# A transformer attention stage: projection fills spread over all steps of a group, the rank product three steps later, and two scaled copies moved from VectorE to ScalarE

**Trace summary.** How to read it: one execution, slowest core, us unless ns; L and a number is a source line. 1 busy time by engine, 2 the same in 40 slices (tenths; PEclk the granted TensorE clock), 3 DMA queues, 4 the chain that set the end, 5 groups by cost and what they waited for, 6 DMA issues and landing times.

```text
span 1414.2 us, 25976 instructions
## 1 busy us (share of the span) xinstructions
PE 1239.7 (88%) x8965; PEld 1125.0 (80%) x8965; DVE 763.0 (54%) x2145; ACT 475.0 (34%) x1083; POOL 461.5 (33%) x579
## 2 busy tenths in 40 slices
PE   2677999999999999999999999989881699999991
PEld 1566888888988888888888888878771689999991
DVE  4386264674574575557547446565553345555554
ACT  0343543543242344234234234223220323333330
POOL 5540232432362263254235235235253011121110
PEclk9877996996696697689669669666755899999996
DMA  8401000000000000000000000000004831111128
GB/s 175 86 27 44 9 1 1 10 2 9 13 14 9 11 16 9 9 16 11 1 16 11 9 3 16 9 4 15 9 18 102 189 102 42 39 39 42 39 66 240
DMA packets 62965, 52.58 MB, mean 37 GB/s; under 512 B 29071, under 2 KB 57220, under 8 KB 62869
## 3 DMA queue, kind: packets, MB, share of 16 engines
q1 hardware_dynamic: 42003, 35.90, 10.2%
q0 software_dynamic: 11024, 12.83, 3.4%
q10 hardware_dynamic: 9842, 2.57, 0.9%
HBM read 32.69 MB, written 18.48 MB: 36 GB/s over the span
## 4 chain that ended last, share of the span: by engine, by line
PE 70%; DVE 14%; DMA 6%; issue 4%; ACT 2%; POOL 2%; ACTq 1%; DVEq 0%; SPq 0%; POOLq 0%
PE bank L1372 13%; PE bank L1443 8%; PE s_pair L1546 8%; PE bank L1479 7%; PE bank L1558 6%; PE bank L1429 6%; PE bank L1490 5%; PE s_pair L1416 3%; PE s_pair L1412 3%; PE bank L1494 2%; DMA y_d<-y_row,xt 2%; PE bank L1513 1%; DVE score L1148 1%; DMA xt<-xs_d 1%; DVE txt_h L1005 1%
## 5 line engine op out<-in xcount | busy, mean ns | idle before, releaser
L729 POOL TENSOR_TENSOR score<-score,smax 96x384 f32<-96x384 f32 x192 | 160.8, 838 | 407.4 <-DVE smax L1151 406.3
L1443 PE MATMUL bank<-v,eT 96*96 96x65 f32 (+1 forms) x1536 | 190.7, 268 | 0.6 <-ACT eT L868 0.6
L1443 PEld LDWEIGHTS bank<-v,eT 96*96 96x96 f32 x1536 | 184.1, 201 | 2.9 <-ACT eT L868 0.9
L868 ACT COPY eT<-bank 96x384 f32<-96x384 f32 x192 | 91.2, 475 | 231.8 <-PE bank L1429 231.8
L1546 PE MATMUL s_pair<-xT,w_now 96*128 96x128 f32 (+1 forms) x1296 | 156.4, 277 | 3.2 <-DVE w_now L464 1.8
L1546 PEld LDWEIGHTS s_pair<-xT,w_now 96*128 96x128 f32 (+1 forms) x1296 | 154.6, 194 | 3.8 <-DVE xT L1262 3.8
L782 POOL DMA_INDIRECT y_d<-y_row,xt x54 | 51.9, 962 | 248.6 <-DVE y_row L1285 248.6
L1429 PE MATMUL bank<-ident,score 96*96 96x96 f32 x768 | 121.5, 290 | 1.7 <-ACT score L873 1.7
L1558 PE MATMUL bank<-w_now,hidT 128*128 128x192 f32 x648 | 117.4, 332 | 0.0
L710 POOL TENSOR_TENSOR ln_rstd<-ln_var,neg_half 96x1 f32<-96x1 f32 (+2 forms) x72 | 48.9, 681 | 208.9 <-DVE ln_var L1191 114.2
L1151 DVE TENSOR_REDUCE smax<-score 96x4 f32<-96x384 f32 x192 | 105.4, 549 | 6.6
(11 more groups left out here) (240 smaller groups left out, 2321.1 us busy)
## 6 DMA issues: line engine op xcount, KB each, us to landing
experts_w<-in_L_ffn_w SPq DMA_DIRECT2D x16, 576.0 KB
xt<-xs_d SPq DMA_DIRECT2D x54, 97.0 KB, 1.9
r_d<-r_out SPq DMA_DIRECT2D x8, 279.0 KB
txt_d<-txt_h SPq DMA_DIRECT2D x22, 84.0 KB, 1.7
h_in<-txt_d SPq DMA_DIRECT2D x8, 231.0 KB
last_r<-r_d SPq DMA_DIRECT2D x3, 576.0 KB, 7.6
last_ya<-y_d SPq DMA_DIRECT2D x3, 576.0 KB, 8.7
last_yb<-y_d SPq DMA_DIRECT2D x3, 576.0 KB, 7.1
```

The lines of the kernel that those rows point to most:

```text
L729: pool.tensor_tensor(score[:, k % 4], score[:, k % 4], smax[:, k % 4].unsqueeze(2).broadcast_to([SL, UH, SL]), ALU.subtract).then_inc(s["s ...
L868: act.copy(eT[:, k % 2, :], t_bank[k % 2][0:SL, 0:UH * SL]).then_inc(s["et_out"], 1)
L1443: ins = pe.matmul(z_bank[k % 2][0:SL, h * w:(h + 1) * w], eT[:, k % 2, at * SL:(at + 1) * SL], v, start=True, stop=True)
```

**Timings so far.**

- median of 3 executions: 1413.28 us (1407.27 to 1414.42)
- the profiled execution: 1415.96 us, span 1414.2 us
- TensorE matmuls busy: 1239.7 us (88%)
- VectorE busy: 763.0 us (54%)
- ScalarE busy: 475.0 us (34%)
- GpSimd busy: 461.5 us (33%)
- chain that ended last: TensorE 70%, VectorE 14%
- one scaled copy of turned rows on VectorE (96x96, two per sequence and kind): 365 ns for yT, 369 ns for h2T

**Reference program.**

```python
h = concatenate([tok(x), txt(x_txt, ...)], axis=1)              # (32, 93, 192)
h = h + attn(layernorm(h))          # 12 heads of 64: q, k, v projections, causal softmax, output product
# then ffn(layernorm(h)), inside which:
qkv = (_ln(x, ln1_g, ln1_b) @ qkv_w)                             # 12 heads of 16
x = x + attention(q, k, v) @ proj_w + proj_b
h2 = _ln(x, ln2_g, ln2_b)
wts, sel = top_k(h2 @ gate_w + gate_b, 2); wts = softmax(wts)
res = sum over e of cw[:, e] * (gelu(h2 @ w1[e] + b1[e]) @ w2[e] + b2[e])   # 8 experts, hidden 768
return h + x + res
```

**Change tried.** The 20 projections of the next group take five of every six places over all 24 (none in places 5, 11, 17 and 23, where the output product of a sequence stands). The transposes of the group after that go to places 20 and 21 and write a second buffer of nT and nT_lo; its statistics run in places 6 to 9 and its norms in 12 to 15 (before 14 to 17 and 19 to 22). zT, yT, qk2 and the first norm come one place later. The rank product moves from four to seven places behind the gate, and VectorE's fifth routing stage from place 8 to place 12. h_in has three buffers in place of two, r_out one in place of two. The copies that scale and shift yT and h2T, two of 96x96 each, are made by ScalarE (activation with scale and bias) and no longer by VectorE.

```diff
@@ -84,11 +84,11 @@
 ROUND = G * PER
 
 
-AFTER = {"zT": 9, "wo": 11, "yT": 13, "qk2": 14, "v2": 16, "z2T": 28, "pj": 30, "h2T": 33}
-NORM1, NORM3 = AFTER["wo"] + 1, AFTER["pj"] + 1
+AFTER = {"zT": 10, "wo": 11, "yT": 14, "qk2": 15, "v2": 16, "z2T": 28, "pj": 30, "h2T": 33}
+NORM1, NORM3 = AFTER["wo"] + 2, AFTER["pj"] + 1
 GATE = PER * (G - 1) + AFTER["h2T"] + 1
-EX, RANK, SCATTER = GATE + 2, GATE + 4, GATE + 6
-RES, STATS0, NORM0 = 2, 14, 19
+EX, RANK, SCATTER = GATE + 2, GATE + 7, GATE + 9
+RES, STATS0, NORM0, TURN0 = 2, 6, 12, 20
 STEPS = PER * (B - G) + SCATTER + TOPK * G
 
 
...
@@ -123,14 +123,13 @@
 def fills_of(t):
 
     if t < 0:
-        return projections(0)
+        return projections(0)[:-2] + [("nT", 1, 0), ("nT", 1, 1)] + projections(0)[-2:]
     n, place = divmod(t, ROUND)
     wide = []
-    if n + 1 < NG:
-        if place < 2:
-            wide = [("nT", n + 1, place)]
-        elif place < 2 + len(projections(0)):
-            wide = [projections(n + 1)[place - 2]]
+    if n + 1 < NG and place % PER < PER - 1:
+        wide = [projections(n + 1)[place // PER * (PER - 1) + place % PER]]
+    if n + 2 < NG and 0 <= place - TURN0 < 2:
+        wide += [("nT", n + 2, place - TURN0)]
     own = []
     for what, after in AFTER.items():
         q = seq_at(t, after)
...
@@ -207,8 +206,8 @@
         neg_half = sb("neg_half", [SL, G])
         from_end = sb("from_end", [SL, E])
         dest0 = sb("dest0", [SL, G, TOPK])
-        h_in = sb("h_in", [SL, 2, G, D])
-        nT = sb("nT", [HALF + 1, 2, GT])
+        h_in = sb("h_in", [SL, 3, G, D])
+        nT = sb("nT", [HALF + 1, 2, 2, GT])
         v1 = sb("v1", [SL, 2, G, HEADS, DH1 + 1])
         v2 = sb("v2", [SL, 2, HEADS, DH2 + 1])
         runsum = sb("runsum", [SL, E])
...
@@ -234,10 +233,9 @@
 
         scope[0] = weights_scope
         kT = sb("kT", [128, 2, PAIRS, GT])
-        nT_lo = sb("nT_lo", [HALF, 2, GT])
+        nT_lo = sb("nT_lo", [HALF, 2, 2, GT])
         n0 = sb("n0", [SL, G, D])
 
-        filler = sb("filler", [128, 4 * KP + KP // 128 * D + 2 * KP + 4 * D - 2 * PAIRS * GT - 2 * GT - G * D])
 
 
         text_scope = ctx.enter_context(ExitStack())
...
@@ -530,10 +528,10 @@
 
             def load_h(n):
 
-                at_least(sp, s["ln0_norm"], (n - 1) * G)
-                at_least(sp, s["res_ready"], (n - 1) * G)
-                sp.dma_start(h_in[0:N_PATCH, n % 2], img_d.rearrange("(b s) d -> s b d", s=N_PATCH)[:, n * G:(n + 1) * G, :]).then_inc(s[f"h_loaded{n % 2}"], 16)
-                sp.dma_start(h_in[N_PATCH:S, n % 2], txt_d.rearrange("(b s) d -> s b d", s=S_TXT)[:, n * G:(n + 1) * G, :]).then_inc(s[f"h_loaded{n % 2}"], 16)
+                at_least(sp, s["ln0_norm"], (n - 2) * G)
+                at_least(sp, s["res_ready"], (n - 2) * G)
+                sp.dma_start(h_in[0:N_PATCH, n % 3], img_d.rearrange("(b s) d -> s b d", s=N_PATCH)[:, n * G:(n + 1) * G, :]).then_inc(s[f"h_loaded{n % 3}"], 16)
+                sp.dma_start(h_in[N_PATCH:S, n % 3], txt_d.rearrange("(b s) d -> s b d", s=S_TXT)[:, n * G:(n + 1) * G, :]).then_inc(s[f"h_loaded{n % 3}"], 16)
 
             def store_text(i, p):
                 if (at := tile_at(i, p, 5)) is not None:
...
@@ -758,8 +757,8 @@
                 if q is not None:
                     n, g = divmod(q, G)
                     evacuated(pool, "pj", q)
-                    at_least(pool, s[f"r_stored{n % 2}"], n // 2 * 16)
-                    pool.tensor_tensor(r_out[:, n % 2, g], x2[:, q % 2], h_res[:, q % (2 * G)], ALU.add).then_inc(s["r_ready"], 1)
+                    at_least(pool, s[f"r_stored{(n + 1) % 2}"], (n + 1) // 2 * 16)
+                    pool.tensor_tensor(r_out[:, g], x2[:, q % 2], h_res[:, q % (2 * G)], ALU.add).then_inc(s["r_ready"], 1)
                     pool.wait_ge(s["ln3_norm"], q + 1)
                     at_least(pool, s[f"scattered{n % 2}"], n // 2 * (16 * TOPK * G))
                     pool.tensor_copy(rows[:, n % 2, 1, g, 0:D], rows[:, n % 2, 0, g, 0:D]).then_inc(s["rows_copied"], 1)
...
@@ -842,15 +841,15 @@
                     act.copy(f1[:, par, :], f1all[:, bass.ds(tile, 1), :].rearrange("p a b -> p (a b)")).then_inc(s["f1_ready"], 1)
             text(-1, 1)
 
-            def copy_nT(bank, pair):
-                return act.copy(nT[0:HALF].bitcast(F32R)[:, :, pair * 2 * SL:(pair + 1) * 2 * SL].rearrange("p c (g t) -> p c g t", g=2),
+            def copy_nT(bank, n, pair):
+                return act.copy(nT[0:HALF, n % 2].bitcast(F32R)[:, :, pair * 2 * SL:(pair + 1) * 2 * SL].rearrange("p c (g t) -> p c g t", g=2),
                                 bank[0:HALF, 0:4 * SL].rearrange("p (g c t) -> p c g t", g=2, c=2))
 
             def first_nT():
                 act.wait_ge(s["attn_pool_consts"], 1)
                 for pair in range(2):
                     act.wait_ge(s["fill_done"], pair + 1)
-                    copy_nT(g_bank[pair], pair).then_inc(s["nT_hi"], 1)
+                    copy_nT(g_bank[pair], 0, pair).then_inc(s["nT_hi"], 1)
             text_steps(act, text, {NT + 3: first_nT})
 
 
...
@@ -879,7 +884,7 @@
                     what, n = label[0], label[1]
                     if what == "nT":
                         bank, free = filled(act, *label)
-                        copy_nT(bank, label[2]).then_inc(s["nT_hi"], 1)
+                        copy_nT(bank, n, label[2]).then_inc(s["nT_hi"], 1)
                     elif what == "q":
                         c = label[2]
                         bank, free = filled(act, *label)
...
@@ -902,6 +907,11 @@
                         for par in range(2):
                             act.mul(q2T[:, n % 2, par], parts[:, 0], parity[:, par:par + 1])
                         act.copy(k2T[:, n % 2], parts[:, 1]).then_inc(free, 1)
+                    elif what == "yT":
+                        affine_copy(*filled(act, *label), yT[:, n % 2], g1col, b1col)
+                    elif what == "h2T":
+                        g = n % G
+                        affine_copy(*filled(act, *label), h2T[:, :, g * SL:(g + 1) * SL], g2col, b2col)
                     elif what == "v2":
                         bank, free = filled(act, *label)
                         act.copy(v2[:, n % 2, :, 0:DH2], bank[0:SL, 0:D].rearrange("p (h e) -> p h e", e=DH2)).then_inc(free, 1)
...
@@ -1011,8 +1021,8 @@
 
             def stats0(n, j):
 
-                dve.wait_ge(s[f"h_loaded{n % 2}"], (n // 2 + 1) * 32)
-                dve.bn_stats(ln0["stats"][:, j], h_in[:, n % 2, j]).then_inc(s["ln0_stats"], 1)
+                dve.wait_ge(s[f"h_loaded{n % 3}"], (n // 3 + 1) * 32)
+                dve.bn_stats(ln0["stats"][:, j], h_in[:, n % 3, j]).then_inc(s["ln0_stats"], 1)
                 dve.wait_ge(s["ln0_stats"], n * G + j + 1)
                 dve.bn_aggr(ln0["mv"][:, j], ln0["stats"][:, j]).then_inc(s["ln0_mv"], 1)
                 if j == G - 1:
...
@@ -1046,19 +1056,13 @@
 
             def first_rest():
                 for pair in range(2):
-                    rest_nT(g_bank[pair], pair, pair + 1).then_inc(s[f"fill_free{pair}"], 1)
+                    rest_nT(g_bank[pair], 0, pair).then_inc(s[f"fill_free{pair}"], 1)
             text_steps(dve, text, {NT: first_stats, NT + 1: first_norms, NT + 4: first_rest})
 
 
 
             for par in range(2):
                 dve.wait_ge(s[f"text_stored{par}"], 16 * (NT // 2))
-
-            def affine_copy(bank, free, to, scale, shift):
-
-                for c in range(2):
-                    ins = dve.tensor_scalar(to[:, c], bank[0:HALF, c * SL:(c + 1) * SL], scale[:, c:c + 1], shift[:, c:c + 1], ALU.mult, ALU.add)
-                ins.then_inc(free, 1)
 
             wide3 = [SL, G, E]
 
...
@@ -1139,6 +1143,9 @@
                         stats0(1, j)
                     for j in range(G):
                         normalise0(1, j)
+                    for pair in range(2):
+                        bank, free = filled(dve, "nT", 1, pair)
+                        rest_nT(bank, 1, pair).then_inc(free, 1)
                     return
                 unit = unit_at(t)
                 if unit:
...
@@ -1180,7 +1187,7 @@
                     what, q = label[0], label[1]
                     if what == "nT":
                         bank, free = filled(dve, *label)
-                        rest_nT(bank, label[2], 2 * q + label[2] + 1).then_inc(free, 1)
+                        rest_nT(bank, q, label[2]).then_inc(free, 1)
                     elif what == "wo":
                         bank, free = filled(dve, *label)
                         dve.wait_ge(s["res_ready"], q + 1)
...
@@ -1197,15 +1204,13 @@
                         evacuated(dve, *label)
                         stats("ln3", ln3, x2[:, q % 2], q)
                         dve.tensor_scalar(ln3["var"][:, q % 2, 0:1], ln3["mv"][:, q % 2, 1:2], EPS, None, ALU.add).then_inc(s["ln3_var"], 1)
-                    elif what == "yT":
-                        affine_copy(*filled(dve, *label), yT[:, q % 2], g1col, b1col)
```

(53 more changed lines are left out.)

**Effect.** Change in run time: +1.7%.

The changed kernel took 1432.74 us (median of 4, 1427.72 to 1437.51) against 1410.28 us before (median of 4, 1402.2 to 1414.42): ratio 1.0166, 95% interval 1.0103 to 1.0228. It is slower by 1.7%, where 1325 us had been predicted. In a second series, on another chip, six executions took 1430.72 us (1419.33 to 1437.58), ratio 1.0115 (1.0039 to 1.019). The ratios leave out executions more than 1.5% above the fastest of the same kernel, and in the second series these were six of eleven of the kernel before, whose full range (1398.67 to 1435.19 us, median 1420.36) overlaps that of the changed kernel. So the loss is small, some 1%, and its size is uncertain; that the forecast gain did not come is certain.

A forecast was written before the change was run, and what follows sets the result against it. The prediction took TensorE's half-speed clock after short stalls in the attention stage as the cost. Six edge falls removed, 84 us, gave 1413 - 84 = 1329; a few microseconds of small waits more gave 1325 us, range 1240 to 1395.

The forecast's parts named there:

- The slow clock is the cost: Attention stage: TensorE's idle time is small; two falls to half clock cost 28 us per group, 14 us each.
- The fall at the group's edge goes: Group edge, places 22 to 1: projections put there remove this clock fall in six groups, 6 x 14 = 84 us.
- The routing fall stays: Routing, VectorE's places 4 to 7: clock fall stays in most cases; should VectorE's relief suffice, five more go, 70 us.
- The fifth stage's move comes after the stall: Routing: VectorE's fifth stage moves, but behind TensorE's stall there; no time was put on it.
- The strongest way to a slower kernel: VectorE stalls TensorE elsewhere, twice or more per group, fills wait for ScalarE's copies: about 1430 us; slower, chance 0.07.
- The copies moved to ScalarE lie in its slack: ScalarE, busy 42.01 us of a group's 116, gets some 6 us more from the moved copies.

**Why the prediction was wrong.**

**Main cause.** Moving the rank product (the small product with which the routing counts the earlier rows of the same expert) three steps later made a new wait, once per group of 24 steps, and this wait started a new stretch at half clock. At the end of each step TensorE runs "fills", projections and other small products that use two PSUM banks in turn. The rank product is the last fill of step 11 of a group, and VectorE read its bank only in step 12, behind the residual, the scores, the softmax output and the statistics of a sequence: 3.5 us after the product was there. The second fill behind it, a projection, idled 1.4 us for that bank. The granted clock then went from 1.00 to 0.50, and stayed there for 30 us. In the two profiles of the changed kernel nine of these ten waits, from 330 to 900 us, came at full clock, and a fall followed each of the nine. With the bank read in its own step, and nothing else altered, the changed kernel took 1359.4 us; with the rank product at its old place, 1353.3 us. So the later rank product cost 73 to 79 us, and the rest of the change alone gains 57 us on the kernel before (1353.3 against 1410.3 us). The old order with only the rank product moved got slower too, by 2.0%. The link from wait to fall is strong but not strict: with the scaled copies back on VectorE, one wait of 1.44 us for the same bank, at full clock, was followed by no fall, and that group took 98.4 us where the changed kernel took 122.4. What decided it is open.

**"The slow clock is the cost": right.** A group holds the same work in every variant. Its time multiplied by its mean granted clock gave 88.2 us before (116.0 us at 0.76), 88.4 us after (119.5 at 0.74), 89.0 us with the bank read at once (105.9 at 0.84) and 89.0 us with the copies back on VectorE (134.9 at 0.66). The 88 us that the prediction took for a group without a fall is this number. The idle time itself was small: TensorE waited 7.1 us for the rank bank in five groups, and a group took 13.6 us more with this wait than without.

**"The fall at the group's edge goes": right, but its size was put too high.** The fall is gone from all six edges. The prediction put each at 14 us, 84 us in all. Without the rank wait a group took 105.9 us instead of 116.0, 10 us less; with the rank product at its old place the whole attention stage was 63 us shorter than before (778.0 against 841.4 us, first to last reading of an output product). The first two groups, which have no routing, gained 20.5 us up to the eighth sequence even in the changed kernel. What the sum left out is that a short fall of 4 to 8 us, right behind the gate product, stands in place of the long one. Its cause was not isolated. Nor was it tested which part of the change removed the edge fall: the projections now in places 20 to 23, 0 and 1, or the split of nT moved away, for which TensorE had waited 0.90 us just ahead of the fall.

**"The routing fall stays": right.** TensorE still waited for VectorE's scores there, up to 1.7 us, and the clock was at 0.50 for 27 us. The reason offered for it, the statistics of a later group in places 6 and 7, was not needed: with them moved to places 8 to 11 (on top of the early reading) the group took 105.5 us and the fall stayed.

**"The fifth stage's move comes after the stall": the step that failed.** The move of the rank product and of VectorE's fifth routing stage was put at nothing, because it came behind the stall of the routing. It was weighed as VectorE time, which the move takes from a full place. It was not asked who holds a bank until that stage runs. In its place the runs showed a new wait of 1.4 us per group and a new long fall behind it, 13.6 us per group and 73 to 79 us in all, more than the edges gave back. The diff had the answer: the product in place 11, its reading in 12, behind the long chain of an output product, and a ring of two banks. The before trace had the measure of the other side: in the old place VectorE idled up to 2.30 us for the rank product, and nobody waited for its reading.

**"The strongest way to a slower kernel": the number came true, the mechanism in part.** It named stalls elsewhere, twice or more per group, fills that wait for ScalarE's copies, and 1430 us. Long falls did come as often as before, two per group, but one of them from a single new stall, and no wait of TensorE for ScalarE's yT or h2T shows from 330 to 900 us. That 1430 us was met so closely is luck: it assumes that nothing is gained, where 57 us were gained and over 70 lost. It was given a chance of 0.07, although the change moves many fills and stages at once, each in a queue that keeps its order; here one of them began falls that cost nearly ten times the wait (13.6 us for 1.44).

**"The copies moved to ScalarE lie in its slack": right.** They take 423 ns there and 365 on VectorE, and ScalarE was busy 47.7 us of a group instead of 42.0. Put back on VectorE, they gave TensorE another wait, up to 1.5 us for yT, and the kernel took 1441 us in its faster runs. Three groups then took 133 to 135 us instead of 119.5, and the one behind them 98.4 instead of 122.4.

The Trainium skill, page "TensorE: Matmul & The Clock Gate", section "A second HAM failure mode: psum-queue depth-cycling", tells of a bf16 kernel that cycles through its PSUM banks and idles briefly between bursts, so that the array's clock goes back and forth between its two levels and the throughput suffers. The trace of this float32 kernel agrees: the wait of 1.44 us for one of two banks was followed by 30 us at 0.50.

**What to carry to other kernels.**

When a fill is moved in a schedule, look up who empties its bank, in which step and behind what; in a ring of two banks an emptying one step late stopped TensorE two fills on. Where TensorE's clock falls after short waits, count the falls per period and not the sum of the waits: here each long fall was worth some 14 us, and a change that removed one and added one gained nothing. Test each part of a bundled change by itself; here one part of it hid a gain of 4%.

**What the runs showed of the hardware.**

In the repeated groups of the two kernels the long falls of the granted clock came behind stretches of 4 us in which TensorE had 2.54 to 3.09 us of work, with a single wait of 0.9 to 1.5 us in them. The clock rose again only after 27 to 31 us at 1.2 GHz, although TensorE was busy nearly all of that time; in other places and variants stretches at 0.50 lasted from about 4 us (behind the gate product) to over 80 us (962 to 1,046 us with the rank product back). The clock did not answer in the same way each time. With the old order and the later rank product, the group edge started a fall in some groups (122.8 us each) and none in others (112.8 us, with 4 us at 0.50 behind the gate product), after the same wait of 0.90 us. With the copies back on VectorE, a stretch with 2.56 us of work was followed by no fall, where in the changed kernel one with the same 2.56 us was. And with the same instructions, the image products loaded 12 weights in 1.92 us in one execution and 3.70 us in another, while the granted clock of both stretches reads 1.00.
